# A graph attention and expert kernel: a different order of first loads and of constants on one Trainium2 core

## The diff under test

SyncE now issues `WT`, `a2` and `W` right behind x of batch 0, on a semaphore of their own, then x and adjacency of the next batches, then the other 18 weights. TensorE multiplies `WT` by `a2` before it transposes batch 0. The product of `wq` and `wk` moves to the end of turn 1 on TensorE, and its two VectorE steps to the end of turn 1 on VectorE. The other 16 steps that spread weights, and the three that make `ident_bf` and two masks, move to the ends of turns 2 to 5 on VectorE.

```diff
-SMALL = 21
+SMALL = 18
-    V_CONST, V_FIRST = 24, 6
+    V_CONST, V_FIRST, V_WQK = 24, 3, 5
+    OWN = (2, 3, 4, 5)
     # SyncE
+            early = [(WT[:], t["WT"]), (a2[:], t["a2"]), (W[:, 0:F], t["W"])]
             load_x(batch(0))
+            for dst, src in early:
+                sp.dma_start(dst, src).then_inc(early_in, 16)
+            load_x(batch(1))
+            load_adj(batch(0))
+            load_x(batch(2))
+            load_adj(batch(1))
             for dst, src in small:
                 sp.dma_start(dst, src).then_inc(w_in, 16)
-            load_adj(batch(0))
-            sp.wait_ge(v_const, V_CONST)
+            load_adj(batch(2))
+            load(batch(3))
+            sp.wait_ge(v_const, V_WQK)
             sp.dma_start(k["wqk"][D:2 * D].bitcast(F32), k["wqk"][0:D].bitcast(F32)).then_inc(wqk_in, 16)
             sp.dma_start(k["wqk"][2 * D:3 * D].bitcast(F32), wqk2.bitcast(F32)).then_inc(wqk_in, 16)
-            run_batches(load, 1, B)
+            run_batches(load, 4, B)
     # VectorE, constants
+            def query_weights():
+                dve.wait_ge(wqk_mm, 1)
+                ...
+                ch.step(nc.vector.tensor_copy(part1, prod))
+                ch.settle()
+                ch.step(nc.vector.tensor_tensor(part2, prod, part1.bitcast(F32), ALU.subtract))
+            def own_weights(n):
+                if n == 0:
+                    ch.step(nc.vector.tensor_copy(k["ident_bf"][:], ident[:]))
+                    ch.step(nc.vector.tensor_reduce(pick_dn[:], ...))
+                    ch.step(nc.vector.tensor_reduce(pick_nd[:], ...))
+                    dve.wait_ge(w_in, 16 * SMALL)
+                    ch.settle()
+                ch.step(nc.vector.tensor_scalar(k["wv"][:, cols], stage["wv"][:], own_dn, None, ALU.mult))
+                ch.step(nc.vector.tensor_scalar(k["w1"][:, cols], stage["w1"][:], own_nd, None, ALU.mult))
+                ch.step(nc.vector.tensor_scalar(k["w2"][:, cols], stage["w2"][:], own_nd, None, ALU.mult))
+                ch.step(nc.vector.tensor_scalar(k["gate"][...], stage["gw"][...], own_nd, None, ALU.mult))
     # VectorE, end of a turn, behind turn_copy(g, 3)
+                if bt.num == 1:
+                    query_weights()
+                if bt.num in OWN:
+                    own_weights(OWN.index(bt.num))
     # TensorE: first turn of the probabilities
-                    pe.wait_ge(v_const, V_CONST)
+                    pe.wait_ge(v_const, V_WQK)
     # TensorE, end of a turn
+                if bt.num == 1:
+                    pe.wait_ge(w_in, 16 * SMALL)
+                    ...                                  # 16 products of wq and wk, as before
+                    ins.then_inc(wqk_mm, 1)
     # TensorE, prologue
+            pe.wait_ge(early_in, 48)
+            nc.tensor.matmul(b_ed[:, 0:2], WT[:], a2[:], start=True, stop=True).then_inc(wa_mm, 1)
             pe.wait_ge(S["xn"], 1)
             turn(b_xT, ...)
-            pe.wait_ge(w_in, 16 * SMALL)
-            nc.tensor.matmul(b_ed[:, 0:2], WT[:], a2[:], start=True, stop=True).then_inc(wa_mm, 1)
-            ...                                          # 16 products of wq and wk
             pe.wait_ge(v_const, V_FIRST)
```

More of the change, by code:

```diff
@@ L208, in phase_gnn @@
     b_x2 = psum("b_x2", [P, N])
-    w_in, p_const, v_const = sem("w_in"), sem("p_const"), sem("v_const")
+    early_in, w_in, p_const, v_const = sem("early_in"), sem("w_in"), sem("p_const"), sem("v_const")
     wa_mm, wqk_mm, wqk_in = sem("wa_mm"), sem("wqk_mm"), sem("wqk_in")
-    V_CONST, V_FIRST = 24, 6
+    V_CONST, V_FIRST, V_WQK = 24, 3, 5
     x_in = [sem(f"x_in{i}") for i in range(B)]
@@ L234, in _ @@
         def _(sp):
-            small = [(W[:, 0:F], t["W"]), (WT[:], t["WT"]), (a2[:], t["a2"]), (k["hl_w"][:], t["hl_wT"]),
+            early = [(WT[:], t["WT"]), (a2[:], t["a2"]), (W[:, 0:F], t["W"])]
+            small = [(wq, t["wq"]), (wk[:], t["wk"]), (k["hl_w"][:], t["hl_wT"]),
                      (k["hl_b"][:], t["hl_b"]), (k["fgate"][:], t["fgateT"]), (k["b1"][:], t["b1"]),
@@ L239, in _ @@
                      (k["fn_gT"][:], t["fn_gT"]), (k["fn_bT"][:], t["fn_bT"]),
-                     (wq, t["wq"]), (wk[:], t["wk"]), (stage["wv"][:], t["wvT"]),
+                     (stage["wv"][:], t["wvT"]),
                      (stage["w1"][:], t["fc1T"]), (stage["w2"][:], t["fc2T"]), (stage["gw"][:], t["gate_wT"])]
@@ L371, in turn_copy @@
                 nc.vector.tensor_copy(probT[:, m], b_pT[:, m % 2]).then_inc(S["probT_v"], 1)
+            ch = Chain(dve, v_const, V_CONST, 0)
+            def query_weights():
+                dve.wait_ge(wqk_mm, 1)
+                prod = b_pT[0:D, 0].rearrange("p (n e d) -> p n e d", n=NH, e=NE)
+                part1, part2 = (w.rearrange("p n (d e) -> p n e d", e=NE) for w in (k["wqk"][0:D], wqk2))
+                ch.step(nc.vector.tensor_copy(part1, prod))
+                ch.settle()
+                ch.step(nc.vector.tensor_tensor(part2, prod, part1.bitcast(F32), ALU.subtract))
+                assert ch.k == V_WQK
+            def own_weights(n):
+                if n == 0:
+                    ch.step(nc.vector.tensor_copy(k["ident_bf"][:], ident[:]))
+                    ch.step(nc.vector.tensor_reduce(pick_dn[:], ident[:].rearrange("p (d n) -> p n d", n=NH), AX.X, ALU.add))
+                    ch.step(nc.vector.tensor_reduce(pick_nd[:], ident[:].rearrange("p (n d) -> p n d", n=NH), AX.X, ALU.add))
+                    dve.wait_ge(w_in, 16 * SMALL)
+                    ch.settle()
+                own_dn, own_nd, cols = pick_dn[:, n:n + 1], pick_nd[:, n:n + 1], slice(D * n, D * n + D)
+                ch.step(nc.vector.tensor_scalar(k["wv"][:, cols], stage["wv"][:], own_dn, None, ALU.mult))
+                ch.step(nc.vector.tensor_scalar(k["w1"][:, cols], stage["w1"][:], own_nd, None, ALU.mult))
+                ch.step(nc.vector.tensor_scalar(k["w2"][:, cols], stage["w2"][:], own_nd, None, ALU.mult))
+                ch.step(nc.vector.tensor_scalar(k["gate"][:, :, 4 + NE * n:4 + NE * n + NE],
+                                                stage["gw"][:].rearrange("p (n e) -> p n e", n=NH),
+                                                own_nd, None, ALU.mult))
+                if n == NH - 1:
+                    ch.end()
             def body(bt):
@@ L449, in _ @@
             norm_variance(True, False)
-            ch = Chain(dve, v_const, V_CONST, 0)
             dve.wait_ge(p_const, 14)
[L454 to L457, removed]
             dve.wait_ge(wa_mm, 1)
@@ L463, in _ @@
             assert ch.k == V_FIRST
[L464 to L479, removed]
             run_batches(body, FIRST, LAST)
@@ L630, in body @@
                     turn(b_x2, xn2[:].rearrange("p t f -> p (t f)")).then_inc(S["x2T"], 1)
+                if bt.num == 1:
+                    pe.wait_ge(w_in, 16 * SMALL)
+                    for n in range(NH):
+                        for e_ in range(NE):
+                            ins = nc.tensor.matmul(b_pT[0:D, 0, P * n + D * e_:P * n + D * e_ + D], wq[:, n, e_], wk[:, n],
+                                                   start=True, stop=True)
+                    ins.then_inc(wqk_mm, 1)
                 if bt.num == RESID:
+                    pe.wait_ge(v_const, V_CONST)
                     pe.wait_ge(S["score"], B * T)
```

## The program it belongs to

```python
# layer 1, for each graph
h = layernorm(x) @ W
e = leaky(h @ a_src [:, None] + h @ a_dst [None, :])    # 512 x 512 scores
e = where(adj > 0, e, -9e15)
x = x + elu(softmax(e) @ h)
# layer 2, for each graph
sx = per_head(layernorm(x) @ hl_w) + hl_b
q, k, v = sx @ wq (4 experts), sx @ wk, sx @ wv
att = softmax(causal(q @ k.T)) @ v                      # 4 heads x 4 experts
mixed = sum over experts of softmax(gate_w(att) + gate_b) * att
x = x + gated(layernorm(feed_forward(layernorm(mixed + resid))))
```

## Baseline

| what | us |
|---|---|
| median of 3 runs (lowest to highest) | 1269.15 (1265.04 to 1270.59) |
| the profiled execution's own time, beside its span | 1270.78, 1269.0 |
| busy PE, DVE, POOL, ACT over the span | 1114.5, 974.3, 692.6, 643.4 |
| DVE busy in 0 to 30, 30 to 60, 60 to 120 us | 13.67, 23.48, 52.70 |
| x of batch 0: issue, its statistics begin | 0.73, 3.63 |
| SP issues 21 weights: first, last | 1.23, 10.75 |
| SP issues adjacency of batch 0; x of batch 1 | 11.22; 19.77 |
| POOL has normalized batch 0 (two passes) | 6.20 to 8.43 |
| first leaky scores on ACT (L495) begin | 18.90 |
| statistics of batch 1 begin; first masked score on DVE | 22.68; 25.45 |
| first transposed x of batch 1 (PE L564) begins | 28.42 |
| median landing of x_all, adj after issue in 0 to 60 us | 5.7, 5.3 |

### Its profile

The page is one execution under the profiler, slowest core; times in us unless marked ns, Lnnn a source line. Parts: engine busy times, 40 slices in busy tenths (PEclk is TensorE's granted clock), DMA queues, the critical chain, the costliest instruction groups (busy, mean ns, idle before and its releaser), DMA issues.

```text
span 1269.0 us, 22192 instructions
## 1 busy us (share of the span) xinstructions
PE 1114.5 (88%) x7590; PEld 610.9 (48%) x7590; DVE 974.3 (77%) x2573; ACT 643.4 (51%) x1249; POOL 692.6 (55%) x615
## 2 busy tenths in 40 slices
PE   3887888699899999999999999999999999999842
PEld 2554555354545555454545454545454545455421
DVE  4898996567788787878887878887888888887542
ACT  2886886145454555445544555454545454545410
POOL 3576775023455555656565655646564655555653
PEclk8898999589999999999999999999999999999965
DMA  5332340676373746364646465655555464644000
GB/s 149 125 125 84 125 108 1 94 100 93 53 101 62 102 66 94 60 94 59 94 61 94 68 92 77 92 76 83 77 83 78 76 92 61 96 68 57 11 9 8
DMA packets 74528, 99.74 MB, mean 79 GB/s; under 512 B 8240, under 2 KB 35280, under 8 KB 74416
## 3 DMA queue, kind: packets, MB, share of 16 engines
q1 hardware_dynamic: 74416, 98.32, 47.4%
HBM read 21.36 MB, written 4.19 MB: 20 GB/s over the span
## 4 chain that ended last, share of the span: by engine, by line
PE 52%; DVE 22%; DMA 10%; POOL 6%; issue 5%; SPq 2%; ACT 2%; POOLq 0%; DVEq 0%; ACTq 0%
PE b_p L1202 10%; PE b_out L1239 9%; PE b_p L1219 7%; PE b_sum L1252 6%; DVE b_p L921 6%; DMA QS_high<-q 4%; DMA QS_low<-mrow 4%; PE b_tail L1340 3%; PE b_p L1222 3%; PE b_hp L590 2%; PE b_tail L1190 2%; POOL rstd L301 2%; PE b_p L1207 2%; DVE fx L1003 2%; DVE s_row_max L926 1%
## 5 line engine op out<-in xcount | busy, mean ns | idle before, releaser
L921 DVE CUSTOM_DVE_ANT_0 b_p<-b_p,causal 128x512 f32<-128x512 f32 (+1 forms) x512 | 316.5, 634 | 127.2 <-PE b_p L1202 126.9
L875 POOL TENSOR_TENSOR s_prob<-s_prob,s_prob_j 128x512 f32<-128x512 f32 x192 | 254.6, 1349 | 212.5 <-PE b_out L1239 206.9
L1180 ACT ACTIVATE s_prob_j<-b_p 128x512 f32<-128x512 f32 x384 | 219.9, 595 | 166.6 <-PE b_p L1219 111.8
L1180 ACT ACTIVATE s_prob<-b_p 128x512 f32<-128x512 f32 x256 | 152.6, 597 | 246.2 <-PE b_p L1219 146.5
L1202 PE MATMUL b_p<-KS,QS_low 96*128 96x256 f32 (+3 forms) x512 | 176.1, 402 | 21.5 <-DVE s_row_max L921 17.3
L1202 PE MATMUL b_p<-KS,QS_high 96*128 96x256 f32 (+3 forms) x512 | 157.6, 364 | 0.8
L926 DVE TENSOR_REDUCE s_row_max<-b_p 128x2 f32<-128x512 f32 (+1 forms) x192 | 131.9, 687 | 33.6 <-PE b_p L1207 32.6
L1202 PEld LDWEIGHTS b_p<-KS,QS_low 96*128 96x128 f32 x512 | 90.4, 197 | 134.4 <-DVE s_row_max L921 51.6
L1219 PE MATMUL b_p<-QS_low,KS 98*128 98x512 f32 x320 | 141.5, 442 | 7.8 <-DMA QS_low<-mrow 7.8
L1219 PE MATMUL b_p<-QS_high,KS 98*128 98x512 f32 x320 | 142.7, 447 | 2.0 <-ACT s_prob_j L1180 1.4
L1202 PEld LDWEIGHTS b_p<-KS,QS_high 96*128 96x128 f32 x512 | 88.6, 191 | 81.4 <-DVE s_row_max L926 26.0
(11 more groups left out here) (170 smaller groups left out, 2091.1 us busy)
## 6 DMA issues: line engine op xcount, KB each, us to landing
QS_low<-q SPq DMA_DIRECT2D x96, 256.0 KB, 5.6
QS_high<-q SPq DMA_DIRECT2D x96, 256.0 KB, 6.7
adj<-in_adj SPq DMA_DIRECT2D x16, 1024.0 KB, 5.4
KS<-s SPq DMA_DIRECT2D x48, 256.0 KB, 5.6
live<-live SPq DMA_DIRECT2D x64, 128.0 KB, 8.7
x_all<-in_x SPq DMA_DIRECT2D x16, 256.0 KB, 5.7
out<-fo SPq DMA_DIRECT2D x16, 256.0 KB, 5.1
QS_low<-mrow SPq DMA_DIRECT2D x32, 16.0 KB
```

The lines of the kernel that those rows point to most:

```text
L875: nc.gpsimd.tensor_tensor(to, to, prob_j[:, v - T], ALU.add).then_inc(S["added"], 1)
L921: nc.vector.tensor_tensor_reduce(out=src, in0=src, in1=k["causal"][:, N - width:N], scale=1.0, scalar=-3e38, op0=ALU.add, op1=ALU.max, acc ...
L1180: nc.scalar.activation(prob(h, v).rearrange("p e q -> p (e q)"), b_p2[:, v % 2], ACT.Exp, scale=SCALE).then_inc(S["p2_exp"], 1)
```

## Measured

New time over old: 0.9952, so close to no change.

| what | before | after |
|---|---|---|
| median of 7 runs, us | 1269.15 (1264.37 to 1270.73) | 1261.94 (1259.14 to 1264.16) |
| ratio, 95% interval | | 0.9952 (0.9936 to 0.9969) |
| the profiled execution's own time, beside its span | 1270.78, 1269.0 | 1259.14, 1257.4 |
| first masked score of block 1 begins | 25.45 | 14.97 |
| statistics of batch 2 begin | 28.46 | 19.94 |

The forecast was 1261.5 us, within 1256 to 1266.5. The timeline of the kernel after, 4 to 21 us, answers to the earlier trace rows; columns as there.

The account below looks back on a forecast made before the run. Loads, not arithmetic, were taken to bound the first 30 us. A gain of 8.5 us, up to 10, less 3.3 given back, partly hidden in turn 2, made some 7.5 net: 1261.5 us, range 1256 to 1266.5.

Parts of the forecast that it names:

- main term: First 30 us: loads, not arithmetic, bound the kernel; the statistics of batch 2 begin 8.5 us earlier, up to 10.
- The projection starts at 10.3 instead of 15.19: Start of the kernel: early weights land by about 5 us, so TensorE's projection starts 4.9 us earlier.
- the first masked score at 14.7 instead of 25.45: Turn 1: adjacency 0 and x of batch 1 are there, so masked scores follow leaky scores at about 14.0.
- the statistics of batch 2 near 20 instead of 28.46: End of turn 1: they begin 8.5 us earlier, behind masked scores ending near 17.5 and two query steps of some 2.1.
- the 8.5 to 10 that were expected: Statistics of batch 2: 8.5 us earlier, up to 10 where TensorE's list was the later one.
- Steps between the last probability copy and the statistics cost their full time, 3.3 us in all: VectorE, turns 2 to 5: 16 spreading steps cost 0.6 per turn, the first three 0.9; turn 2 may hide part.
- The later turns and the attention block carry the shift to the end: After the changed turns: later turns and attention block stay as they are and should keep the net some 7.5 us.
- The way to the slower side: Turn 1: late weights stall TensorE, batch 2 statistics begin about 2 us later, kernel about 1274 us; chance of slower 0.05.
- the net of 7.5 us: Whole kernel: the gain at the start less the 3.3 us given back in turns 2 to 5, net some 7.5.

## Review

### Why the prediction was right

The forecast was 1261.5 us and the median 1261.94, because its main term was right: the kernel of before spends much of its first 28 us waiting for loads and constants (VectorE stood idle 7.80 us for the weights and 4.24 us for x of batch 1), and the change lets turn 1 run in that time. The lead below is how much earlier the same turn starts than in the kernel of before; a dip is a short fall of TensorE's granted clock to half.

- *The projection starts at 10.3 instead of 15.19, the first masked score at 14.7 instead of 25.45, the statistics of batch 2 near 20 instead of 28.46.* Measured: 10.40, 14.97 and 19.94. The lead there was 8.52 us, the low end of the 8.5 to 10 that were expected, and 7.91 in a second trace.
- *Why there are 8.5 us to be had.* The main cause is that two gates are lifted together. With only SyncE's wait for all constants moved behind further loads, the statistics of batch 2 came 4.29 us earlier. With the new loads but the constants still made ahead of turn 1 they came 1.88 us earlier, because the last weight lands at 16.4 instead of 12.8 and both engines wait for it. With the constants in later turns but the 18 weights still ahead of the next loads it was 3.61 us. Only with both was it 8.52 us, and only then was the time of the whole kernel below that of before beyond its interval.
- *Steps between the last probability copy and the statistics cost their full time, 3.3 us in all.* The length was read well, 3.1 us (1.39 in turn 2, then 0.57 to 0.58 in each of three turns). What they cost depends on the clock, which the prediction left out. In the two profiles turns 2 to 5 took 45.60 us instead of 44.69, so 0.9 us were lost; but each has a dip in turn 4. With a dip there, turns 4 and 5 took 24.25 and 24.18 us in two traces without the steps and 24.28 and 24.32 in two with them, so the steps cost almost nothing. Without a dip turn 4 took 11.09 us without the steps and 11.65 with them, 0.56 us for 0.58, and turn 3 took 9.34 and 9.69, 0.35 for 0.58. With the 16 steps issued twice, 2.3 us more, the lead at turn 11 was 3.76 instead of 7.51, of which one more dip is about 2.0, and the median was 5.8 us above that of the changed kernel in the same comparison. So full cost held nearly in one turn at full clock and not at all in the turns with a dip. That VectorE has time to spare while TensorE is slow would explain it, but no run shows that, and what the steps cost in an average execution stays open.
- *The later turns and the attention block carry the shift to the end.* From turn 10 to turn 18 the lead stays at 7.5 us within 0.05, and the medians are 7.2 us apart. The two profiles differ by 11.6 us, but about 4 of these come from dips of the granted clock that the execution of before happened to have in block 2: one batch took 61.34 us at a mean clock of 0.97 and 59.77 at 1.00, with the same instructions. A second trace of the changed kernel had its dips elsewhere.
- *The way to the slower side, the 18 weights landing near 25 us behind 2.5 MB.* The last landed at 16.45 instead of 12.83. SyncE issued it at 13.75 instead of 10.75, and its landing took 2.7 us instead of 2.1, so what delayed it was mostly the list of issues ahead of it, some 0.5 us each, and not the bytes. VectorE needed the product of `wq` and `wk` only at 17.82, so nothing stood.

That the net of 7.5 us was so near is in part luck. The prediction's own terms, 8.5 to 10 less 3.3, give 5.2 to 6.7 us; 7.5 takes the upper end and lets turn 2 hide some 0.8. Measured were 8.52 less 0.9, then 7.5 at turn 11: the lead came at its low end, the loss far below what was counted, and the two errors lean against each other. The medians were 7.2 us apart, and 7.0 in a second comparison, while single runs of the changed kernel differ by 5 to 9 us.

### What to carry to other kernels

When a start waits for one semaphore that counts many loads, split off what the first work needs, and look at once for the next gate: here either half of the change alone was worth 2 to 4 us of the 8.5 and did not show clear of noise in the time. What a step placed on a chain of waits costs is read from turns at the same granted clock: here the same step cost 0.56 of its 0.58 us in a turn at full clock and almost nothing in two turns with a dip, and a pair of traces with one dip each made it look cheap. Before a few microseconds are assigned to a stage, compare the granted clock of that stage in both profiles.

### What the runs showed of the hardware

Short dips of TensorE's clock from full to half (2.4 to 1.2 GHz) appear in the midst of busy stretches, with PE busy 57 to 59 us of a 60 us batch. Each costs 1.5 to 1.7 us of a batch in block 2 (five batches of before with one dip against the same batches of after without), and about 2 us over two turns in block 1 (24.25 us for turns 4 and 5 instead of 22.30). Two traces of the same program have them at different times (1062 and 1124 us in one; 340, 582 and 644 in the other), so they are set by the execution and not by the program alone. They are likely a good part of the 5 to 15 us over which the runs of one kernel scatter: over 117 runs of this case a run whose mean granted clock was 0.001 lower took about 0.67 us longer than others of the same kernel. The dips in those runs were not counted.

In the trace of before, the 21 weights issued by SyncE landed 1.7 to 2.6 us after their issue, whatever their size between 0.5 and 64 KB. In that of after the first three, issued from 1.23 on, released TensorE at 4.53, while the 18 others, behind 2.5 MB of batches, took 2.5 to 8.0 us. The Trainium skill, page "DMA: Bandwidth & Descriptors", section "Anatomy of one DMA — SWDGE (gpsimd) path", gives a fixed cost of about 2.0 us for a transfer on GpSimd's path; the loads of the kernel before went by SyncE's and show about the same.
